# Small steps of the expert stage moved into the last soft-MoE batch, and expert products in two fp16 parts

## The chip, the cores and the metric

The kernel runs on one core of one Trainium2 chip. The metric is the device time of one execution in microseconds, lower is better. Before the change the three timed executions gave 988.62, 989.98 and 989.97 us, median 989.97.

## What is computed

The reference is a block of four layers on x, 4 batches of 256 tokens of 256 channels (1024 tokens, eight tiles of 128). Each layer adds its result to x. A top-k mask feeds a feed-forward layer, a ternary one follows, then a GRU over 256 time steps feeds a soft mixture of 16 experts with 128 slots each, and at last a block attention feeds a top-2 mixture of 8 experts. The change touches the end:

```python
x = x + soft_moe(gru(cond, x))                         # this sum is x3 below
# conditioning of the last layer, per batch
blocks = x.reshape(B, 8, 32, D).sum(axis=2)            # 8 block sums
keys = blocks @ Wk.T ; keys = keys / rms(keys) * rms_weight
attn = softmax(keys @ cond[1])
x_in = layernorm(x + (attn @ blocks) @ Wo.T) * ln_gamma + ln_beta
# top-2 experts, per token
logits = clip(x_in @ gate_w.T, -50, 50); top 2, softmax over them
out = x_in @ W.T + sum over the two experts of weight * (sparse matrix of the expert) @ x_in
x = x + out
```

The sparse matrix of each of the 8 experts is built dense in the GRU stage, so the last step is one product of each token tile with `w_cat`, 256 x 2304 (W and eight experts), and a weighted sum of its nine pieces of 256 columns.

## The kernel before

The program is a sequence of stages with a block boundary between them at which the engines meet: top-k, the two feed-forward layers, `phase_gru` (L815), `phase_soft_moe` (L1116) and `phase_experts` (L1723). Inside a stage every engine has its own queue of instructions, in an order written out by hand, and engines wait for each other by semaphores. A queue is strictly in order.

**GRU stage.** 256 time steps of about 1.63 us, each a round of TensorE (L961), ScalarE (L1031 to L1038) and VectorE (L1091 to L1098). Beside it POOL makes values and TensorE multiplies them (L1006) into the dense form of the expert matrices; ScalarE's `sparse_out` (L1020, its instruction L1026) copies each finished half, 128 x 256, from PSUM into `w_cat` in fp32, 16 times in all. The base matrix W is loaded into `w_cat` by SP.

**Soft MoE.** For each of four batches the products are cut in four quarters q of four experts. On TensorE the steps are `slots_in` (L1274; its matmul is L1285), `sums` (L1289), `transposes` (L1260, matmul L1271), `hidden` (L1304, L1317), `slots_out` (L1321, L1330 and L1335) and `mix` (L1339, L1347). Between the steps of batch b stand the logits of batch b+1 (`ahead`), so in the last batch, b = 3, these places are empty. ScalarE and VectorE copy results out of PSUM (`in_`, `copy_t`, `out_`), apply GELU, invert the sums (`invert`, L1605) and scale (`divide`, L1613). `result` (L1625) adds a batch to the tokens; the tokens are then x3.

**Expert stage.** It starts when all of the soft MoE has ended. First come seven loads on SP (L1786), masks on POOL, and then one chain over all four batches at once: block sums on TensorE (L1814), keys (L1819), their squares, root and score (L1874 to L1901), softmax over blocks (L1879, L1904 to L1910), attended sum (L1915, L1917), projection (L1828, L1834), layer norm of eight tiles on VectorE (L1923 to L1941), transposes (L1851), scale and shift of the channels on ScalarE and VectorE (L1884, L1937), router products (L1839) and the top-2 gates on VectorE (L1947 to L1969). After the router TensorE makes the main products (L1868), five PSUM banks per tile, all fp32:

```python
for c in range(KC):
    t = pe.matmul(bank[3 + n][:, 0:w], y_chan[:, i, c, :], k.w_cat[:, c, n * 2 * D:n * 2 * D + w], start=(c == 0), stop=(c == KC - 1))
```

VectorE takes the nine pieces of a tile one after the other (L1979 for the first, L1982 for eight more); each waits for the one before by a semaphore, and a bank may be written again by the next tile when its pieces have been taken. SP sends a finished tile out (L1789).

## Time and profile before

| | |
|---|---|
| timed executions, us | 988.62, 989.98, 989.97; median 989.97 |
| profiled execution, us | 985.78 |
| its span, us | 984.0 |
| mean granted TensorE clock | 0.728 |
| TensorE busy | 860.5 us, 87% |
| VectorE busy | 558.6 us, 57% |
| ScalarE busy | 380.3 us, 39% |
| POOL busy | 220.3 us, 22% |

All rows shown are of one profiled execution. Its own time is 985.78 us, the span from first to last instruction is 984.0. Times in rows are microseconds from the start of the span. PE is TensorE, PEld its weight loads, DVE VectorE, ACT ScalarE, POOL GpSimd, SP the engine that issues transfers. The granted clock is a share of 2.4 GHz; 0.5 is 1.2 GHz. The GRU stage ends at 649 us, the soft MoE at 882.7, the expert stage's main products run from 917.5 to 981.

### The profile page before, as it was taken

The page shows a single profiled execution, that of the slowest core. Times are in us where ns is not written, and L with a number is a line of the kernel's source. Part 1 is how long each engine was busy: PE and PEld are TensorE (multiplying, and loading weights), DVE is VectorE, ACT ScalarE, POOL GpSimd, SP SyncE. Part 2 cuts the span into 40 slices and gives each one's busy share as a digit, 9 for nine tenths or more (in the row PEclk, how much of TensorE's full clock was granted, in tenths as well). Part 3 has the DMA queues.
Part 4 walks back from the last instruction along what each step waited for, and adds up shares of the span by engine and source line. Part 5 has one row for each costly group of instructions (what it writes and reads, how often), then busy time and mean ns, then how long its engine had stood idle before and what let it go on. Part 6 is the DMA issues. An engine that isn't in the chain of part 4 may idle for free. (4 is left out here: it accounts for less than half of the span.)

```text
span 984.0 us, 31953 instructions
## 1 busy us (share of the span) xinstructions
PE 860.5 (87%) x13121; PEld 632.1 (64%) x13121; DVE 558.6 (57%) x2074; ACT 380.3 (39%) x1608; POOL 220.3 (22%) x400
## 2 busy tenths in 40 slices
PE   0888778749999999999999999965999999785998
PEld 0776655527888877778888878642565756463644
DVE  5899687645555544444444444456657574735655
ACT  3554656443333333333333333344353535422100
POOL 4000194003222466522222222233000000000000
PEclk9999798775555555555555555557999999995799
DMA  8400000000000000000000000020000000000000
GB/s 287 165 0 0 1 1 1 0 12 3 3 3 3 4 3 3 4 3 3 3 4 3 4 4 3 3 100 0 1 1 1 1 2 1 2 20 6 6 16 22
DMA packets 10606, 17.25 MB, mean 18 GB/s; under 512 B 2992, under 2 KB 8368, under 8 KB 10032
## 3 DMA queue, kind: packets, MB, share of 16 engines
q1 hardware_dynamic: 10480, 15.45, 4.8%
q8 instruction: 93, 1.52, 0.7%
q14 instruction: 33, 0.27, 0.1%
HBM read 14.40 MB, written 1.05 MB: 16 GB/s over the span
## 5 line engine op out<-in xcount | busy, mean ns | idle before, releaser
L961 PEld LDWEIGHTS psum<-parts,w_hh_parts 128*128 128x128 f16 x8192 | 240.8, 104 | 89.0 <-DVE parts L1094 89.0
L961 PE MATMUL psum<-parts,w_hh_parts 128*128 128x4 f16 (+1 forms) x8192 | 260.7, 168 | 3.5 <-DVE parts L1094 3.1
L880 POOL TENSOR_SCALAR values<-hot,gated_parts 128x256 f16<-128x256 f16 x256 | 123.3, 482 | 272.1 <-DVE parts L1098 247.4
L1006 PE MATMUL psum<-values,hot 128*128 128x256 f16 x512 | 169.7, 435 | 0.0
L1031 ACT ACTIVATE r_gate<-psum 128x8 f32<-128x8 f32 x256 | 46.6, 182 | 239.1 <-PE psum L961 239.1
L1091 DVE TENSOR_TENSOR_SCAN n_in<-r_gate,psum 128x24 f32<-128x24 f32 x256 | 52.1, 204 | 139.5 <-ACT r_gate L1031 139.5
L1094 DVE TENSOR_TENSOR_SCAN parts<-k_gate,steps 128x24 f16<-128x24 f32 x256 | 53.4, 208 | 82.4 <-ACT steps L1038 82.4
L931 PE MATMUL psum<-x_parts,w_ih_parts 128*128 128x64 f16 x576 | 90.1, 321 | 0.0
L1006 PEld LDWEIGHTS psum<-values,hot 128*128 128x128 f16 x512 | 75.5, 181 | 0.0
L1868 PE MATMUL psum<-w_cat,y_chan 128*128 128x512 f32 (+1 forms) x160 | 63.6, 560 | 0.0
L1036 ACT ACTIVATE k_gate<-psum 128x8 f32<-128x8 f32 x256 | 46.3, 181 | 37.4 <-PE psum L961 0.2
L334 PE MATMUL psum<-hit,ones_bf 128*128 128x64 bf16 x1024 | 48.7, 199 | 12.9 <-DVE hit L428 12.9
L1285 PE MATMUL psum<-hot,tok_w 128*128 128x512 f16 x192 | 46.0, 391 | 11.8 <-DVE tok_w L1569 6.9
L1038 ACT ACTIVATE steps<-n_in 128x8 f32<-128x8 f32 x256 | 53.0, 207 | 0.5 <-DVE n_in L1091 0.5
L1034 ACT ACTIVATE steps<-steps 128x8 f32<-128x8 f32 x255 | 52.7, 207 | 0.0
L334 PEld LDWEIGHTS psum<-hit,ones_bf 128*128 128x128 bf16 x1024 | 38.0, 101 | 22.3 <-DVE hit L428 16.9
L1868 PEld LDWEIGHTS psum<-w_cat,y_chan 128*128 128x128 f32 x160 | 31.0, 195 | 32.2 <-issue 24.8
L1098 DVE TENSOR_TENSOR parts<-steps,parts 128x8 f16<-128x8 f32 x255 | 44.8, 176 | 8.8
L1248 PE MATMUL psum<-mu_hi,x_chan 128*128 128x512 f16 x128 | 44.6, 399 | 4.9 <-DVE x_chan L1535 2.7
L1796 POOL MEMSET in_block<- 128x4 f32 x1 | 0.1, 102 | 210.4 <-POOLq L1126 210.4
L931 PEld LDWEIGHTS psum<-x_parts,w_ih_parts 128*128 128x128 f16 x576 | 46.6, 133 | 0.0
L1095 DVE TENSOR_TENSOR_SCAN steps<-k_gate,steps 128x24 f32<-128x24 f32 x256 | 46.5, 182 | 0.0
(329 smaller groups left out, 1345.2 us busy)
## 6 DMA issues: line engine op xcount, KB each, us to landing
w<-in_w_dram SPq DMA_DIRECT2D x2, 1024.0 KB, 11.1
mu_unit<-in_mu_dram SPq DMA_DIRECT2D x1, 2048.0 KB, 14.5
bw<-in_bw_dram SPq DMA_DIRECT2D x2, 1024.0 KB, 18.0
moe_w<-in_moe_w_dram SPq DMA_DIRECT2D x2, 1024.0 KB, 5.9
x_tok<-in_x_dram SPq DMA_DIRECT2D x4, 256.0 KB, 3.4
x_chan<-in_x_chan_dram SPq DMA_DIRECT2D x1, 1024.0 KB, 8.6
out_dram<-acc SPq DMA_DIRECT2D x8, 128.0 KB, 1.7
w_ih<-in_w_ih_dram SPq DMA_DIRECT2D x1, 768.0 KB, 6.7
```

The source lines that it names most:

```text
L334: t = pe.matmul(bank[COUNT_BANK[b]][:, 0:TALLY], ones_bf[:, :], hit[:, b, n * TALLY:(n + 1) * TALLY], start=(n == 0), stop=(n == KC * S // ...
L880: pool.tensor_scalar(values[:, pair % RING, part, :], k.hot[:, 1, n, :], gated_parts[:, part, n, e:e + 1], 0.0, ALU.mult, ALU.add).then_in ...
L931: pe.matmul(gate(q, m, c), w_ih[:, u, c, m * P:(m + 1) * P], x_parts[:, v, c, :].rearrange("p (b t) -> p b t", b=B)[:, :, blk * BLK:(blk + ...
L961: return pe.matmul(out, w, state, start=False, stop=last, skip_group_check=True)
L1006: p = pe.matmul(bank[4 + c][:, 0:D], k.hot[:, 0, n, c * P:(c + 1) * P], values[:, pair % RING, part, :], start=(n == 0 and part == 0), sto ...
L1031: act.activation(r_gate[:, :, 2], bank[R_BANK[q]][:, j * GC:(j + 1) * GC], ACT.Sigmoid, scale=HSC ** -2).then_inc(s["r"], 1)
L1034: act.activation(steps[:, t, :, 1], steps[:, t, :, 2], ACT.Copy, scale=-1.0)
L1038: act.activation(steps[:, t, :, 0], n_in[:, :, 2], ACT.Tanh, scale=HSC ** -2).then_inc(s["n"], 1)
L1091: dve.tensor_tensor_scan(flat(n_in[:, :, :]), flat(r_gate[:, :, :]), bank[N_BANK[q]][:, 3 * j * GC:3 * (j + 1) * GC], 0.0, ALU.mult, ALU.a ...
L1094: dve.tensor_tensor_scan(flat(parts[:, :, :]), flat(k_gate[:, :, :]), flat(steps[:, t, :, :]), 0.0, ALU.mult, ALU.add).then_inc(s["hi"], 1)
L1095: dve.tensor_tensor_scan(flat(steps[:, t + 1, :, :]), flat(k_gate[:, :, :]), flat(steps[:, t, :, :]), 0.0, ALU.mult, ALU.add).then_inc(s[" ...
L1868: t = pe.matmul(bank[3 + n][:, 0:w], y_chan[:, i, c, :], k.w_cat[:, c, n * 2 * D:n * 2 * D + w], start=(c == 0), stop=(c == KC - 1))
```

## The change

The stages of the soft MoE and of the experts become one (`phase_moe_experts`), without a boundary between them. The batches form two groups, 0 to 2 and 3. The expert stage's small steps are written as functions of the group. Those of group 0 stand between the steps of the soft MoE's last batch on every engine; those of group 1 stand between the main products and accumulates of the first tiles. Tensors of the expert stage are laid over earlier ones (`w_ih`, `w_hh`, `mu_parts`, `x_chan`), and PSUM places are chosen anew. The seven loads and POOL's masks are issued early in the soft MoE. The projection multiplies with the attended sum broadcast over 128 columns and so needs no separate pick of the batch. All channel halves are now scaled by ScalarE.

The main products use two fp16 parts of each operand and three products (high x high, high x low, low x high). `w_cat` has two fp16 parts: ScalarE writes the high one, 16 new VectorE instructions (`sparse_lo`) in the GRU stage the low one, and POOL makes both parts of W at the end of the GRU stage. For the tokens ScalarE makes the high part, POOL the low one. The scales YSC and CSC are taken out in the gates and in the first accumulate.

The core of the diff:

```diff
-    k.w_cat = sb("w_cat", [P, KC, (1 + E3) * D])
+    k.w_cat = sb("w_cat", [P, 2, KC, (1 + E3) * D], F16)
...
+            pool.wait_ge(s["wcat"], 16)
+            pool.tensor_scalar(w_base[:, :, :], w_base[:, :, :], CSC, 0.0, ALU.mult, ALU.add).then_inc(s["base"], 1)
+            pool.wait_ge(s["base"], 1)
+            pool.tensor_copy(k.w_cat[:, 0, :, 0:D], w_base[:, :, :]).then_inc(s["base"], 1)
+            pool.wait_ge(s["base"], 2)
+            pool.tensor_tensor(k.w_cat[:, 1, :, 0:D], w_base[:, :, :], k.w_cat[:, 0, :, 0:D], ALU.subtract).then_inc(s["base"], 1)
...
+            def sparse_lo(e, c):
+                dve.wait_ge(s["sparse_hi"], 2 * e + c + 1)
+                piece = slice((e + 1) * D, (e + 2) * D)
+                dve.scalar_tensor_tensor(k.w_cat[:, 1, c, piece], bank[4 + c][:, 0:D], CSC / GSC, k.w_cat[:, 0, c, piece], ALU.mult, ALU.subtract).then_inc(s["sparse_out"], 1)
...
+                e, n = t // (2 * NSC), t % (2 * NSC)
+                if n < 2 and e:
+                    sparse_lo(e - 1, n)
...
+    GROUPS = (range(0, B - 1), range(B - 1, B))
...
+            def main(i, ns):
+                for n in ns:
...
+                    for c in range(KC):
+                        for p, (u, v) in enumerate(PAIRS):
+                            t = pe.matmul(bank[MAIN_BANK[n]][:, 0:w], y_parts[:, u, i, c, :], k.w_cat[:, v, c, n * 2 * D:n * 2 * D + w],
+                                          start=(c == 0 and p == 0), stop=(c == KC - 1 and p == 2))
```

TensorE's order in the last batch and after it (`conditioned` runs a step of group 0 in the last batch only):

```diff
                 slots_in(b, 0)
                 sums(b, 0)
+                conditioned(block_sums)
                 ahead(0)
                 transposes(b, 0)
                 transposes(b, 1)
+                conditioned(block_keys)
                 ahead(1)
...
                 hidden(b, 0)
+                conditioned(score_row)
                 ahead(2)
...
                 slots_in(b, 2)
+                conditioned(attention)
                 sums(b, 2)
                 hidden(b, 1)
                 slots_out(b, 0)
+                conditioned(project)
                 ahead(4)
                 ahead(5)
                 slots_in(b, 3)
...
                 mix(b, 0)
                 mix(b, 1)
+                conditioned(to_channels)
                 if more:
                     largest_row(b + 1)
                 slots_out(b, 3)
                 mix(b, 2)
+                conditioned(router)
                 if more:
                     largest_all(b + 1)
                 mix(b, 3)
+
+            main(0, (0, 1, 2))
+            block_sums(1)
+            main(0, (3, 4))
+            block_keys(1)
+            main(1, (0, 1, 2, 3))
+            score_row(1)
+            main(1, (4,))
+            main(2, (0, 1, 2))
+            attention(1)
+            main(2, (3, 4))
+            project(1)
+            main(3, range(5))
+            main(4, (0, 1, 2))
+            to_channels(1)
+            main(4, (3, 4))
+            main(5, (0, 1))
+            router(1)
+            main(5, (2, 3, 4))
+            main(6, range(5))
+            main(7, range(5))
```

ScalarE's order in the last batch:

```diff
                 in_(b, 0)
                 copy_t(b, 1)
                 copy_t(b, 3)
+                conditioned(key_squares)
+                conditioned(key_root)
                 in_(b, 1)
+                conditioned(row_exp)
+                if not more:
+                    copy_t(b, 5)
+                    copy_t(b, 7)
                 gelu(b, 0)
...
                 out_(b, 2)
+                conditioned(root)
+                conditioned(channels_out)
...
                 out_(b, 3)
+                conditioned(channels_hi)
```

VectorE's order; `stood` adds the projection to three tiles and takes their statistics and moments:

```diff
                 in_(b, 0)
                 invert(b, 0)
+                conditioned(copy_blocks)
...
                 copy_t(b, 2)
+                conditioned(key_dot)
                 in_(b, 1)
+                conditioned(key_score)
                 invert(b, 1)
                 divide(b, 0)
+                conditioned(row_shift)
...
                 copy_t(b, 6)
+                conditioned(row_attn)
                 in_(b, 2)
+                conditioned(attend)
                 invert(b, 2)
...
                 in_(b, 3)
+                stood((0, 1, 2))
                 invert(b, 3)
                 divide(b, 2)
                 out_(b, 1)
...
                 divide(b, 3)
                 out_(b, 2)
+                stood((3, 4, 5))
+                conditioned(variances)
+                conditioned(normalise)
...
+            gates(0)
+            copy_blocks(1)
+            gates_done(0)
+            accumulate(0, (0, 1, 2, 3))
+            key_dot(1)
+            accumulate(0, (4, 5, 6, 7))
+            key_score(1)
+            accumulate(0, (8,))
+            accumulate(1, (0, 1, 2, 3))
+            row_shift(1)
+            accumulate(1, (4, 5, 6, 7, 8))
+            row_attn(1)
+            accumulate(2, (0, 1, 2, 3, 4, 5))
+            attend(1)
+            accumulate(2, (6, 7, 8))
+            accumulate(3, (0, 1))
...
+            accumulate(3, (2, 3, 4, 5, 6, 7, 8))
+            normalise(1)
+            accumulate(4, range(E3 + 1))
+            accumulate(5, range(E3 + 1))
+            gates(1)
+            accumulate(6, (0,))
+            gates_done(1)
+            accumulate(6, range(1, E3 + 1))
+            accumulate(7, range(E3 + 1))
```

Between `accumulate(3, (0, 1))` and the rest of tile 3 stand the shifts, statistics, moments and variances of tiles 6 and 7.

## Rows read from the trace of the kernel before

**Rows 1.** The chain that ended last: start us, us, engine, line, instructions

```profile
883.76 4.66 PE psum L1814 x32
...
893.00 1.28 ACT L1879
...
917.61 62.59 PE psum L1868 x156
...
981.40 0.48 DVE acc L1982
```

**Rows 2.** Windows of the two stages: us, busy per engine, granted clock, DMA

```profile
882.20:917.50 35.30, 22.82 (x101) 18.11 (x101) 16.12 (x60) 10.10 (x18) 1.65 (x6) 0.56 0.06 17
917.50:984.00 66.50, 63.55 (x161) 30.90 (x161) 38.31 (x91) 0.21 (x1) 0.00 (x0) 0.98 0.05 16
```

**Rows 3.** The main products by form: count | busy us, mean ns | idle

```profile
L1868 PE MATMUL psum<-w_cat,y_chan 128*128 128x512 f32 x128 | 57.8, 605 | 0.0
```

**Rows 4.** Timeline of fp16 products at 2.4 GHz: start, us, engine, line

```profile
860.84 2.76 PE L1285 MATMUL psum<-hot,tok_w 128*128 128x512 f16 x12
...
870.24 5.41 PE L1347 MATMUL psum<-slot_out,mu_unit 128*128 128x256 f16 x48
...
876.77 5.41 PE L1347 MATMUL psum<-slot_out,mu_unit 128*128 128x256 f16 x48
```

**Rows 5.** Timeline: five accumulates in a row on VectorE

```profile
925.12 2.83 DVE L1982 SCALAR_TENSOR_TENSOR acc<-psum,gate,acc 128x256 f32<-128x256 f32 x5 [0.46 <-DVE acc L1982]
```

**Rows 6.** Timeline of the last batch's waits, TensorE and VectorE

```profile
846.59 1.05 PE L1271 MATMUL psum<-ident_half,hot 128*128 128x128 f16 x16 [2.69 <-DVE mu_unit L1591]
...
863.64 0.69 DVE L1598 COPY slot_in<-psum 128x512 f32<-128x512 f32 x1 [0.19 <-PE psum L1285]
...
866.09 0.36 DVE L1613 TENSOR_TENSOR hid<-psum,den 128x256 f32<-128x256 f32 x1
...
866.60 1.09 PE L1317 MATMUL psum<-slot_in,moe_w 128*64 128x128 f32 x16 [0.16 <-DVE hid L1613]
...
869.04 0.39 PE L1330 MATMUL psum<-b_parts,pick_e 48*128 48x256 f16 x4 [1.35 <-DVE slot_out L1618]
```

**Rows 7.** Windows of 2 us: busy per engine and granted clock

```profile
844.00:846.00 2.00, 0.00 (x0) 0.00 (x0) 2.00 (x3) 1.02 (x1) 0.00 (x0) 1.00 0.01 4
...
884.00:886.00 2.00, 2.00 (x20) 2.00 (x20) 0.00 (x0) 0.00 (x0) 0.78 (x2) 1.00 0.93 278
886.00:888.00 2.00, 2.00 (x13) 2.00 (x13) 0.00 (x0) 0.00 (x0) 0.00 (x0) 0.59 0.19 30
...
920.00:922.00 2.00, 2.00 (x5) 0.91 (x4) 1.52 (x9) 0.21 (x1) 0.00 (x0) 0.88 0.00 0
```

**Rows 8.** Timeline of small steps on VectorE and ScalarE

```profile
900.10 3.32 DVE L1923 TENSOR_TENSOR y<-psum,x_tok 128x256 f32<-128x256 f32 x8 [1.31 <-PE psum L1834]
903.33 2.70 DVE L1926 BATCH_NORM_STATS2 stats<-y 128x6 f32<-128x256 f32 x8
...
907.29 1.06 DVE L1941 TENSOR_SCALAR y<-y,mv,rstd 128x256 f32<-128x256 f32 x3
...
908.48 1.31 ACT L1884 ACTIVATE y_chan<-psum,beta,gamma 128x128 f32<-128x128 f32 x3 [1.47 <-PE psum L1851]
...
917.65 0.23 DVE L1950 TENSOR_SCALAR logits<-psum 128x64 f32<-128x64 f32 x1 [1.87 <-PE psum L1839]
...
921.18 0.17 DVE L1963 TENSOR_SCALAR gap<-gap 128x8 f32<-128x8 f32 x1 [0.28 <-ACT gap L1886]
...
922.48 0.42 DVE L1979 TENSOR_TENSOR acc<-psum,x_tok 128x256 f32<-128x256 f32 x1
```

**Rows 9.** Timeline: end of the GRU stage

```profile
647.95 0.20 DVE L1091 TENSOR_TENSOR_SCAN n_in<-r_gate,psum 128x24 f32<-128x24 f32 x1 [0.59 <-ACT r_gate L1031]
...
648.34 0.66 ACT L1026 ACTIVATE w_cat<-psum 128x256 f32<-128x256 f32 x2
...
649.26 0.31 POOL L1191 MEMSET b<- 112x256 f32 x1 [9.49 <-POOLq L828]
```

More of the change, by code:

```diff
@@ L43 @@
 GSC = 512.0
+YSC = 16.0
+CSC = 64.0
 class Chain:
@@ new lines, in phase_moe_experts @@
+        pri = sb("pri", [P, E3])
+        pri_i = sb("pri_i", [P, E3], I32)
+        best = sb("best", [P, 2, NT])
+        mark = sb("mark", [P, NT, E3])
+        first = sb("first", [P, NT])
+        pick = sb("pick", [P, 2, NT, E3])
+        gap = sb("gap", [P, 4, NT])
+        gate = sb("gate", [P, NT, E3])
+        x = {n: k.sem("ex_" + n) for n in
+             ("load query up iota inb blk blkc key ksq ksd sd score srow shift erow attn attb att proj y var stat agg rstd norm yt yc yhi ylo "
+              "logit dve gap_in egap main acc").split()}
@@ new lines, in block_keys, with score_row @@
+            def block_keys(g):
+                nb = NB * len(GROUPS[g])
+                pe.wait_ge(x["load"], 16 * 7)
+                pe.wait_ge(x["blkc"], g + 1)
+                for c in range(KC):
+                    t = pe.matmul(bank[KEY_BANK[g]][0:nb, 0:D], blocks[:, c, 0:nb], wk[:, c, :], start=(c == 0), stop=(c == KC - 1))
+                t.then_inc(x["key"], 1)
+            def score_row(g):
+                nb = NB * len(GROUPS[g])
+                pe.wait_ge(x["score"], g + 1)
+                pe.matmul(bank[BLK_BANK[g]][0:1, 0:nb], kstat[0:nb, 3:4], k.ident[0:nb, 0:nb], start=True, stop=True).then_inc(x["srow"], 1)
@@ new lines, in attention, with project @@
+            def attention(g):
+                nb = NB * len(GROUPS[g])
+                pe.wait_ge(x["attn"], g + 1)
+                pe.matmul(bank[KEY_BANK[g]][:, D:D + nb], k.ones[0:1, :], row[:, 3, 0:nb], start=True, stop=True).then_inc(x["attb"], 1)
+            def project(g):
+                pe.wait_ge(x["att"], g + 1)
+                for n, b in enumerate(GROUPS[g]):
+                    at, lo = PROJ_AT[b]
+                    for c in range(KC):
+                        t = pe.matmul(bank[at][:, lo:lo + D], attended[:, c, n:n + 1].broadcast_to([P, P]), wo[:, c, :], start=(c == 0), stop=(c == KC - 1))
+                    t.then_inc(x["proj"], 1)
@@ L1376, in ahead, with conditioned @@
                         logits(b + 1, g)
+                def conditioned(step):
+                    if not more:
+                        step(0)
                 if b:
@@ L1505, in _, with conditioned @@
                 more = b + 1 < B
+                def conditioned(step):
+                    if not more:
+                        step(0)
                 in_(b, 0)
@@ L1527, in _ @@
                         exp_hi(b + 1, q)
+            gap_exp(0)
+            key_squares(1)
+            key_root(1)
+            row_exp(1)
+            root(1)
+            channels_out(1)
+            channels_hi(1)
+            gap_exp(1)
         @block.vector
@@ new lines, in accumulate @@
+            def accumulate(i, ms):
+                dst = acc[:, i % 3, :]
+                for m in ms:
+                    if m == 0 and i >= 3:
+                        dve.wait_ge(s_out[i % 3], 16 * (i // 3))
+                    dve.wait_ge(x["main"], 5 * i + m // 2 + 1)
+                    part = bank[MAIN_BANK[m // 2]][:, m % 2 * D:(m % 2 + 1) * D]
+                    if m == 0:
+                        t = dve.scalar_tensor_tensor(dst, part, 1.0 / (YSC * CSC), x3[:, i, :], ALU.mult, ALU.add)
+                    else:
+                        dve.wait_ge(x["acc"], (E3 + 1) * i + m)
+                        t = dve.scalar_tensor_tensor(dst, part, gate[:, i, m - 1:m], dst, ALU.mult, ALU.add)
+                    t.then_inc(x["acc"], 1)
@@ L1676, in ahead, with conditioned, stood @@
                         drain(b + 1, g)
+                def conditioned(step):
+                    if not more:
+                        step(0)
+                def stood(which):
+                    if not more:
+                        for i in which:
+                            shifted_tile(i)
+                        for i in which:
+                            tile_stats(i)
+                        for i in which:
+                            tile_moments(i)
                 in_(b, 0)
                 invert(b, 0)
+                conditioned(copy_blocks)
                 ahead(0)
```

489 lines of the change are left out of this document (244 added, 245 removed).

## The prediction

> **What bounds the kernel now.** I read the chain that ended last first. It runs back from the last accumulate at 981.4 us through 62.6 us of TensorE's main products (L1868) and then through a string of small steps on every engine down to L1814 at 883.8 us [rows 1]; the reader is to see that nothing before that string is in question. The windows of the two stages say what kind of time this is [rows 2]: in the 35.3 us between the last mix of the soft MoE (882.2) and the first main product (917.5) no engine is the bound, since TensorE is busy 22.8 us at a clock of 0.56, VectorE 16.1 and ScalarE 10.1; it is a serial chain. In the 66.5 us after it TensorE is busy 63.6 us at 0.98 and VectorE 38.3, so TensorE sets the pace. Third, the timeline of the last soft-MoE batch (839 to 882 us), because the change fills that batch: TensorE is nearly always busy there, and the few gaps are [rows 6].
>
> Profiled execution: 985.78 us, that is a span of 984.0 and 1.8 around it; the median of the three timed runs is 989.97, 4.2 more. I take the difference of spans and subtract it from the median.
>
> **Part 1, products in two fp16 parts.** Each fp32 product is two instructions; 128 of width 512 and 32 of width 256 belong to eight tiles [rows 3], and 62.59 us for 156 of them [rows 1] is 7.7 us for a tile in the steady part. After, each is three fp16 instructions. At 2.4 GHz twelve fp16 instructions of 512 columns take 2.76 us with the last one's tail of 0.38, so 0.2155 each, and 48 of 256 columns 5.41, so 0.11 each [rows 4]. A tile has 24 of the first and 6 of the second: 5.83 us, eight tiles 46.6. TensorE also gets the fourth batch's steps: 16 fp32 instructions with 4 or 8 columns at 0.10 (20 in 2.00 us at full clock, [rows 7]) = 1.6, eight fp32 of 256 columns at 0.21 = 1.7, transposes and two tiny ones about 1.4. TensorE needs 51.3 us for the main stage.
>
> **Part 2, who is the bound then.** VectorE keeps nine accumulates per tile, each waiting for the one before. Five in a row take 2.83 us [rows 5]: four starts of 0.59 and a last one of 0.48. Nine are 8 x 0.59 + 0.48 = 5.2 us, 41.6 for eight tiles (the first of a tile becomes a scalar_tensor_tensor as well, 0.48 for 0.42). On the same queue now stand the small steps of the fourth batch, between groups of accumulates. By rows: top-2 gates, about 13 chained operations, 3.1 us for six tiles (917.65 to 920.9 for eight, [rows 8]) and 2.8 for two; closing the gates 1.3 each (921.18 to 922.48, [rows 8]); shift by the projection, statistics and moments of two tiles 2.0 (0.41 and 0.34 each, [rows 8]); reciprocal and two normalisations 1.05 (three in 1.06, [rows 8]); key products, score, row maximum, row normalisation and the attended sum 2.6 together by the nearest small operations, 0.17 to 0.42 each with gaps of 0.04.
>
> So, counted from the end of mix of batch 3: TensorE does three groups of tile 0 (3.9) and the block sums (0.9) while VectorE makes the first gates (3.6 with the result), copy of blocks 0.25, gates closed 1.3: VectorE starts to accumulate 6.3 us in. Then 41.6 + small steps 9.7 + about 0.1 for each of nine places where the accumulate chain is broken, 0.9 = **58.5 us**. TensorE's 51.3 fits under that, so **VectorE is the bound of the new main stage**. The output transfer's tail is as before, 984.0 - 981.9 = 2.1: 60.6 us from the end of mix to the end of the span. Before: 984.0 - 882.2 = 101.8 (mix ends with [rows 4]'s last row at 882.18). Gain 41.2.
>
> **Part 3, what the last batch pays.** The steps of batches 0 to 2 stand in its hand-written order; their data (results of batch 2, at 841 us) are there. I followed TensorE's shift from step to step.
> - block_sums, 24 instructions at 0.10 to 0.107 = 2.6 us, goes into the gap of 2.69 us before the third transposes [rows 6]; block_keys, four of 0.21, comes after it uncovered: +0.9.
> - key_squares, square root, exponential stand on ScalarE with a table load of 1.28 us ahead of each new function (one of them in [rows 1]); VectorE's key_score waits for the root before `invert` and `divide`, ScalarE's row_exp before copy_t(5). The half of the transposes that wait for these copies start later: slots_in(2) is at +1.7. attention adds 0.35: +2.0.
> - project, 12 fp32 instructions of 256 columns, 2.6 us, with TensorE without a gap here: +4.6.
> - `stood((0, 1, 2))` on VectorE is queued behind in_(3), which waits for TensorE, and ahead of invert(3) and divide(2), for which hidden(3) waits. It is 3 x (0.41 + 0.34 + 0.08) + gaps = 2.6 us [rows 8]. Before, divide(2) started 2.45 us after in_(3) (863.64, 866.09) and TensorE went on right after (866.60, [rows 6]); there is no cover: +7.2. out_(1) and slots_out(2) keep their distance, 869.04 before [rows 6].
> - `stood((3, 4, 5))` is covered by mix 0 and 1 (5.41 us, [rows 4]), but VectorE has out_(2) first and then 2.6 + variance, root, reciprocal 0.7, so the first normalised tile comes at mix's end + 0.4 and six of them at 0.35 bind to_channels: +2.5, makes +9.7.
> - twelve activations of channels_out at 0.43 [rows 8] are 5.0 us, covered by slots_out(3) and mix(2); router, 24 instructions at 0.107: +2.5, makes **+12.2**. The removed block boundary (0.6 us from 882.2 to the first operation of POOL) is in part 2's difference.
>
> **Part 4, elsewhere.** In the GRU stage 16 sparse_lo (0.48 us by [rows 5]) go into VectorE's wait of 0.59 per step [rows 9]; price if not hidden, between 0 and 16 x 0.5 = 8 us; I take 0, as 0.48 is under 0.59. The last two follow ScalarE's pair (648.34 + 0.66, [rows 9]) at the end: +0.5. POOL's three passes over w_base, four times a 256-column POOL operation or under 4 us, lie in its 9.49 us of idle [rows 9]. Seven more loads on SP are issued in the soft MoE's first microseconds and block nothing behind them; the loads now sit far ahead of their use. POOL's subtracts of y (0.8 each, six before the tile that needs them at 5.8 each) are hidden; if they weren't, 0.8 once.
>
> **Sum.** -41.2 + 12.2 + 0.5 = -28.5: span 955.5, this execution 957.3, against the median 989.97 - 28.5 = **961.5 us**.
>
> **Rivals.**
> A. *TensorE's clock falls in the last batch.* For: it fell to 1.2 GHz (0.59 in the window 886 to 888) while TensorE was busy all the time, but with fp32 instructions of 4 columns after a gap; and it was back only 2.8 us after the main products began (0.88 in 920 to 922) [rows 7]. The new batch has block sums and router of that kind and gaps of 2.6 and 1.5 us with little between. Against: the batch had a gap of 2.7 us with no TensorE work at all (844 to 846) and kept 1.00 [rows 7]. One fall costs 1.4 us (2.8 us at half clock), on the router 2.5 more; one or two of them +1.5 to +5.5: 963 to 967, 964.5 the middle. The Trainium skill (TensorE: Matmul & The Clock Gate, Part 1) has the low clock as the default state that activity releases; by that rule alone the router's stretch would run at 1.2 GHz and the sum be 964.
> B. *The order by hand binds.* TensorE and VectorE wait for each other in turn, at attention, project and to_channels; then up to TensorE's 4.7 us of small steps add to VectorE's 58.5 instead of lying under it: 963 to 966.
> C. *The last batch pays less*, as VectorE and ScalarE have time there and part of `stood` and of the key chain falls into waits that I counted twice, or gates of fewer columns are shorter: 3 to 5 us less, 957.
> D. *Slower than before*: the main products stay at 1.2 GHz, because they wait on VectorE in small pieces. At half clock TensorE needs 102.6 us instead of 58.5: 44 us more, 1005.6. It decides from where about two thirds of the main stage run at the low clock (28.5 + 7.2 of slack out of 51.3). Against: before, the clock stayed 1.00 in that stage with waits between products [rows 2].
> E. *It does not overlap*: a step of the batch waits for something that comes at the end only, and the chain of 35 us is only moved; left is part 1 without VectorE's bound, 8 x 1.9 = 15 at most, less what the batch pays: 985, no change.
>
> **How the numbers follow.** Forecast 0.47 (958.5 to 963.5), A 0.22, B 0.14, C 0.12, D 0.02, E 0.03. The range takes in the forecast, A and B to 967.5 and most of C: 955.5 to 967.5; D, E, both faults at once and the rest of C are left out. About 0.2% (2 us) is what a measurement can tell. Faster 0.95, same 0.02, slower 0.03.
>
> **What would show it.** The first main product at about 894.9 us in the new trace; TensorE idle 2.5 us before hidden(3), ended by VectorE's divide; in the main stage VectorE busy without gaps and TensorE waiting for accumulates; granted clock 1.00 from 880 on; fp16 products 0.215 apart. Wrong would be: a main stage paced by TensorE, a clock of 0.5 in windows after 870, a start of main later than 897, or a GRU stage longer by more than 1 us.

## The result and the profile after

| | before | after |
|---|---|---|
| median of the timed runs | 989.3 us (988.62 to 989.98, 4 runs) | 956.82 us (955.89 to 957.87, 4 runs) |
| ratio | | 0.9672, 95% interval 0.9655 to 0.9689 |
| profiled execution, its span | 985.78, 984.0 | 957.87, 956.1 |

Forecast were 961.5 us and a change of spans of -28.5. The spans differ by -27.9, the medians by -32.5. So the sum of the steps came out within a microsecond of the spans, though its two large terms missed by 2.4 and 2.7 us in opposite directions; the forecast of the median stood 4.7 us too high.

The page of the kernel after, busy time per engine:

```profile
PE 842.6 (88%) x13213; PEld 622.6 (65%) x13213; DVE 562.8 (59%) x2112; ACT 390.9 (41%) x1635; POOL 228.6 (24%) x413
```

The two stages of [rows 2] are now the last batch of the soft MoE with the small steps inside it, and one stage of main products. Windows of these two (us, busy per engine, granted clock, DMA share, GB/s):

```profile
840.75:898.15 57.40, 52.62 (x449) 38.34 (x450) 31.73 (x71) 26.68 (x53) 3.81 (x6) 0.91 0.00 1
898.15:954.00 55.85, 51.84 (x272) 26.59 (x270) 44.68 (x134) 9.01 (x18) 1.30 (x2) 0.99 0.05 17
```

The serial stretch with TensorE two thirds busy at 0.56 of its clock is gone. In the second row VectorE is busy 44.68 of 55.85 us and TensorE 51.84: both are close to full, and the busy share alone doesn't say which of them sets the pace. The chain that ended last does. These are its links in that stage (start, us, engine, line, instructions; L1530 are the main products, L1496 `project`, L2017 and L2014 the accumulates, L1944 the attended sum):

```profile
898.15 4.09 PE psum L1530 x18
...
905.96 1.42 PE psum L1530 x6
907.41 0.50 DVE w_hh L2017
...
919.26 0.18 DVE attended L1944
919.49 1.13 PE psum L1496 x4
920.62 9.72 PE psum L1530 x48
...
936.11 2.62 PE psum L1530 x12
938.75 0.50 DVE w_hh L2017
...
953.49 0.48 DVE w_hh L2017
```

The chain changes engines: TensorE from 898.15 to 907.41 and from 919.49 to 938.75, 28.5 us together, VectorE in the rest. No single engine bounds the stage; they hand the pace to each other, the last time from VectorE to TensorE at `project` of the fourth batch (L1496) and back at 938.75.

The last batch is where the change is paid. TensorE's timeline in it (start, us, engine, line, operation, count, idle before and what ended it):

```profile
840.75 2.75 PE L1394 MATMUL psum<-hot,tok_w 128*128 128x512 f16 x12 [1.64 <-issue]
...
844.20 2.84 PE L1469 MATMUL psum<-in_block,x_tok 128*128 128x4 f32 x24
846.90 1.59 PE L1380 MATMUL psum<-ident_half,hot 128*128 128x128 f16 x16
848.42 1.90 PE L1477 MATMUL psum<-w_ih,blocks 128*24 128x256 f32 x4
...
864.99 2.86 PE L1496 MATMUL psum<-w_ih,attended 128*128 128x256 f32 x12
...
875.44 1.09 PE L1426 MATMUL psum<-slot_in,moe_w 128*64 128x128 f32 x16 [2.16 <-DVE hid L1889]
877.88 0.57 PE L1439 MATMUL psum<-b_parts,pick_e 48*128 48x256 f16 x4 [1.35 <-DVE slot_out L1894]
878.25 1.92 PE L1444 MATMUL psum<-moe_w,hid_t 64*128 64x256 f32 x8
880.10 6.02 PE L1456 MATMUL psum<-slot_out,mu_unit 128*128 128x256 f16 x48
...
888.68 2.79 PE L1456 MATMUL psum<-slot_out,mu_unit 128*128 128x256 f16 x24
891.31 2.74 PE L1513 MATMUL psum<-gate_w,mu_lo 128*128 128x8 f32 x24
893.91 4.24 PE L1456 MATMUL psum<-slot_out,mu_unit 128*128 128x256 f16 x24
```

Counted from the batch's first slots_in (839.38 before, 840.75 after), each step that both kernels have starts later by:

| step | forecast | measured | what it is |
|---|---|---|---|
| slots_in of quarter 1 | +0.9 | +2.5 | block sums in the gap as forecast; then a clock fall |
| slots_in of quarter 2 | +1.7 | +2.5 | the key chain costs nothing more |
| slots_in of quarter 3 | +4.6, with `project` | +5.5 | `project` 2.7 |
| hidden of quarter 3 | +7.2 | +7.5 | 2.16 idle, ended by `divide` |
| mix of quarters 0 and 1, start | | +8.5 | a second clock fall, 1.0 of its 1.6 |
| slots_out of quarter 3 | +9.7 | +10.5 | `to_channels` 1.4, and the second fall's last 0.6 in mix |
| end of mix of quarter 3 | +12.2 | +14.6 | router 2.6, a third clock fall 1.45 |

Same product, two durations: 24 of mix take 2.79 us at 888.68 and 4.24 at 893.91. Windows of 2 us show the granted clock around the three places (the columns of [rows 7]):

```profile
844.00:846.00 2.00, 2.00 (x22) 1.80 (x18) 1.97 (x5) 0.13 (x1) 0.00 (x0) 1.00 0.00 0
846.00:848.00 2.00, 2.00 (x24) 2.00 (x24) 1.58 (x3) 0.00 (x0) 0.00 (x0) 0.81 0.00 0
848.00:850.00 2.00, 2.00 (x9) 0.71 (x7) 0.44 (x1) 1.02 (x1) 0.00 (x0) 0.50 0.00 0
...
876.00:878.00 2.00, 0.65 (x12) 0.41 (x10) 1.46 (x3) 0.99 (x3) 0.00 (x0) 0.99 0.00 0
878.00:880.00 2.00, 2.00 (x12) 1.22 (x8) 0.16 (x1) 0.69 (x2) 0.00 (x0) 0.50 0.00 0
...
894.00:896.00 2.00, 2.00 (x16) 1.58 (x15) 0.38 (x1) 1.05 (x1) 2.00 (x4) 0.76 0.00 0
896.00:898.00 2.00, 2.00 (x12) 1.38 (x10) 0.11 (x1) 0.00 (x0) 0.18 (x1) 0.50 0.00 0
```

Three falls to 1.2 GHz: right behind the block sums, behind two waits of 2.16 and 1.35 us, and right behind the router. In the first and the third TensorE is busy for the whole 2 us of every window.

The balance, from the batch's start to the end of the span: 144.6 us before (839.38 to 984.0), 115.35 after (840.75 to 956.1), -29.3. Of it the batch pays +14.6, and the distance from the end of mix to the end of the span goes from 101.8 (882.2 to 984.0) to 57.95 (898.15 to 956.1), -43.9. Forecast were +12.2 and -41.2. The batch starts 1.4 later than before, but 1.8 of lateness is there already at the GRU's first step (229.79 against 227.95). Counted from that step, the span goes from 756.1 to 726.35 us, -29.7: that the whole spans differ by just 27.9, so near to the forecast's 28.5, is in part the chance of this late start.

### The profile page after: what moved, and what is told of

The parts are those of the page before. It is cut to its first block and busy times, and to the rows that moved or that the text cites. A ratio compares the mean times of both kernels' runs of the same rounds, so it can differ in the third digit from the quotient of the medians.

```text
span 956.1 us, 32209 instructions
## 1 busy us (share of the span) xinstructions
PE 842.6 (88%) x13213; PEld 622.6 (65%) x13213; DVE 562.8 (59%) x2112; ACT 390.9 (41%) x1635; POOL 228.6 (24%) x413
## 3 DMA queue, kind: packets, MB, share of 16 engines
HBM read 14.39 MB, written 1.05 MB: 16 GB/s over the span
## 5 line engine op out<-in xcount | busy, mean ns | idle before, releaser
L1331 POOL TENSOR_TENSOR x_chan<-mu_lo,x_chan 128x256 f16<-128x256 f32 x8 | 5.1, 669 | 251.5 <-ACT x_chan L1730 251.5
L1530 PE MATMUL psum<-w_cat,x_chan 128*128 128x512 f16 (+1 forms) x240 | 48.3, 359 | 0.0
L1456 PE MATMUL psum<-slot_out,mu_unit 128*128 128x256 f16 x384 | 46.0, 280 | 0.0
```

The lines of the kernel that those rows point to most:

```text
L1456: t = pe.matmul(bank[6 + j][:, 0:D], expl_t[:, u, e, j * P:(j + 1) * P], slot_out[:, v, e, :], start=(e == 0 and n == 0), stop=(e == E2 - ...
L1530: t = pe.matmul(bank[MAIN_BANK[n]][:, 0:w], y_parts[:, u, i, c, :], k.w_cat[:, v, c, n * 2 * D:n * 2 * D + w], start=(c == 0 and p == 0), ...
```

## The experiments

Theories, as they stood after the result. **T**: overlap brings most, fp16 parts the rest; the main stage then goes by VectorE's chained accumulates, and the batch pays for `stood((0, 1, 2))` ahead of `divide` and for the clock falls. Against it stood that TensorE alone bounds the main stage (**TE**), that the waits of 2.16 and 1.35 us would be there anyway (**W**), and that the 4 us between forecast and result come out of the change (**S**). Runs 1 to 4, 5 to 8 and 9 to 11 each shared their runs of the kernel before: medians 988.21, 987.23 and 987.88 us. Positions are given from the GRU's first recurrent product, as its start differs between executions; the last mix stands for the last single product of mix. Runs 5 to 11 are set against run 1 across such sets, in which the kernel before differs by up to 1.0 us, so a difference of a microsecond says nothing there by itself. Beside the medians stand therefore the starts of the last accumulate in the traces: 723.9 in run 1, 720.3 in run 2, 720.4 in run 3.

**1. The changed kernel again**, no edit.

> The changed kernel once more, as the yardstick for the three kernels beside it. Theory (the last batch pays 14.5 us, the main stage is paced by VectorE, the rest of the program is as before): median 956 to 958 us, ratio 0.967, main products start at 897 to 899 us of the span and the last accumulate ends 56 us later. Rival (the 32.5 us gained in the medians come partly from the stages before the GRU ends, since the profiled run of before was 3.5 us quicker than its other runs): the same median, but then the start of the GRU stage moves by 2 us or more between executions of the same kernel.

956.82 us (956.17 to 958.79, 4 runs), ratio 0.968 [0.9662, 0.9699], span 955.4. The last mix starts 668.1 us after the GRU's start, as in the first trace (667.9). Here the gain of medians is 31.4 us.

**2. `stood` ahead of `in_(3)`.** In the kernel after, VectorE waits for TensorE ahead of `in_(3)`, and `stood((0, 1, 2))` is queued behind it:

```profile
870.48 0.69 DVE L1874 COPY slot_in<-psum 128x512 f32<-128x512 f32 x1 [2.87 <-PE psum L1394]
```

Now it stands in that wait, and no longer ahead of the inversion and `divide(2)`.

```diff
+                stood((0, 1, 2))
...
-                stood((0, 1, 2))
```

> stood((0, 1, 2)) stands ahead of in_(b, 3) on VectorE instead of behind it. Theory (it is queued in front of the division for which TensorE's hidden(3) waits, while VectorE stood idle 2.9 us before in_(3)): TensorE's wait of 2.2 us before hidden(3) goes, so 2.2 us less; if the granted clock then does not fall to 0.5 at 878, another 1.7, so 2.2 to 3.9 us less than the changed kernel, 953 to 955. Rival (the wait only moves, in_(3) or the inversion comes later by as much): no change, within 0.5 us.

952.93 us (950.95 to 954.88, 4 runs), ratio 0.9635 [0.9612, 0.9657]: 3.9 less than run 1. TensorE's timeline and the clock behind it:

```profile
872.35 1.09 PE L1426 MATMUL psum<-slot_in,moe_w 128*64 128x128 f32 x16 [0.16 <-DVE hid L1889]
...
875.02 1.03 PE L1444 MATMUL psum<-moe_w,hid_t 64*128 64x256 f32 x8
875.98 5.41 PE L1456 MATMUL psum<-slot_out,mu_unit 128*128 128x256 f16 x48
```

The wait of 2.16 falls to 0.16, the one of 1.35 stays (ahead of the four products at 874.79), and with it alone the clock holds: eight slots_out products take 1.03 for 1.92, mix 5.41 for 6.02. That is 2.0 of waiting and 1.6 of clock; 0.6 are lost again at `to_channels` and 0.2 in the third fall, and the last mix starts at 664.9, 3.2 earlier than in run 1 and 3.0 than in the first trace. W falls for the first wait. The step "there is no cover" was right; `stood` cost 2.0 of waiting for the forecast's 2.6, and 1.6 more by the clock that hangs on it.

**3. Two sums in turn instead of one.** Odd and even accumulates go to two tiles, so that none waits for the one ahead of it; one addition per tile joins them (the first odd one, `m == 1`, starts the second sum; that line isn't shown).

```diff
-                        dve.wait_ge(x["acc"], (E3 + 1) * i + m)
-                        t = dve.scalar_tensor_tensor(dst, part, gate[:, i, m - 1:m], dst, ALU.mult, ALU.add)
+                        dve.wait_ge(x["acc"], (E3 + 1) * i + m - 1)
+                        own = odd[:, i % 2, :] if m % 2 else dst
+                        t = dve.scalar_tensor_tensor(own, part, gate[:, i, m - 1:m], own, ALU.mult, ALU.add)
...
+                    if m == E3:
+                        dve.wait_ge(x["acc"], (E3 + 1) * (i + 1))
+                        dve.tensor_tensor(dst, dst, odd[:, i % 2, :], ALU.add).then_inc(s["ones"], 1)
```

> VectorE keeps two running sums per tile (even and odd pieces) and adds them at the end, so an accumulate waits for the one before the last, not for the last. Theory (VectorE paces the main stage at 0.59 us per chained accumulate): the pitch falls to 0.40 to 0.42, nine and the final addition take 4.2 us for 5.2, TensorE becomes the bound with 5.83 a tile, and the end comes 2.5 to 3.5 us earlier: 953.5 to 954.5. Rival (TensorE paced it already): no change, or 0.5 us slower for eight more additions.

953.42 us (951.27 to 953.91, 4 runs), ratio 0.9635 [0.9618, 0.9653]: 3.4 less than run 1. Accumulates on VectorE's timeline, and TensorE over the main stage:

```profile
911.79 0.48 DVE L2023 SCALAR_TENSOR_TENSOR w_hh<-psum,gate,w_hh 128x256 f32<-128x256 f32 x1
912.18 0.48 DVE L2023 SCALAR_TENSOR_TENSOR junk<-psum,gate,junk 128x256 f32<-128x256 f32 x1
```

```profile
897.40:949.00 51.60, 51.51 (x274) 26.70 (x272) 42.90 (x140) 9.01 (x18) 1.30 (x2) 1.00 0.06 19
```

The starts are 0.39 apart for 0.59 in the chained form of [rows 5]. TensorE is busy 51.51 of 51.60 us: now it is the only bound, at the 51.3 that part 1 gave. So VectorE's chain had cost TensorE 1.6 us in the stage (53.1 in the first trace, from 897.94 to 951.03, for 51.5 here) and 1.8 at its end, where the last accumulates run behind the last product: 3.2 us from the start of the last main product (950.8) to the end of the last accumulate (953.98), 1.4 here (948.6 to 950.0). The Trainium skill (VectorE: DVE Perf Modes, The DRAIN you can't avoid) tells of eight tensor copies that took the same time with a semaphore behind each as with one behind the last. For these accumulates the rows differ, 0.20 us for each wait on the instruction right ahead, and the measurement decides.

**4. Products that keep TensorE busy in the waits**: 16 and 8 of 256 columns, to no use, ahead of the waits for `divide` and `out_`.

```diff
+                if not more:
+                    filler(16)
...
+                if not more:
+                    filler(8)
```

> Sixteen spare fp16 products of 256 columns before hidden(3) of the last batch and eight before slots_out(2), into a free half of PSUM bank 1; they change no result and fill TensorE's waits there. Theory (the fall of the granted clock to 0.5 at 878 to 881 us costs 1.7 us and comes from the two waits of 2.2 and 1.35 us before it): the clock stays 1.00 from 874 to 890 and the time is 1 to 1.7 us less, 955 to 956. Rival (the fall does not cost anything, as VectorE's steps bind there): within 0.4 us of the changed kernel.

954.44 us (953.39 to 955.48, 4 runs), ratio 0.9652 [0.9636, 0.9669]: 2.4 less than run 1, by work added.

```profile
872.57 1.92 PE L1536 MATMUL psum<-hot,ident_half 128*128 128x256 f16 x16
874.80 1.09 PE L1426 MATMUL psum<-slot_in,moe_w 128*64 128x128 f32 x16 [0.31 <-DVE hid L1897]
...
878.43 5.41 PE L1456 MATMUL psum<-slot_out,mu_unit 128*128 128x256 f16 x48
...
892.25 2.78 PE L1456 MATMUL psum<-slot_out,mu_unit 128*128 128x256 f16 x24
```

The data come no sooner, and still mix takes 5.41: the second fall hangs on TensorE's idle time. It is in all seven traces in which TensorE waits about 2.2 and 1.35 us at this place (the first one and runs 1, 3, 5, 7, 9 and 10), and in none of the five in which the first wait is gone or filled (runs 2, 4, 6, 8 and 11). The third fall is absent too (2.78 for the mix behind the router), although the filler stands 15 us ahead of it; that explains why the run gained more than expected, but not why the clock held there.

**5. One of three products.** The kernel leaves out the two products with a low part.

```diff
-                        for p, (u, v) in enumerate(PAIRS):
+                        for p, (u, v) in enumerate(PAIRS[:1]):
```

> Leaves out computation: the main products use the high parts only, one fp16 product of the three, so TensorE has 31 us less to do in the main stage. Theory (VectorE paces that stage): only VectorE's few waits for products go, 2 to 4 us less than the changed kernel, 953 to 955, and the accumulates keep their pitch of 0.59. Rival (TensorE paces it): 15 us less or more, under 942.

955.1 us (953.3 to 956.89, 2 runs), ratio 0.9676 [0.9637, 0.9715], 1.7 less than run 1 (last accumulate at 721.9, 2.0 earlier). TensorE has a third of the main products and the kernel hardly gains:

```profile
L1530 PEld LDWEIGHTS psum<-w_cat,x_chan 128*128 128x128 f16 x78 | 7.0, 113 | 28.3 <-DVE w_hh L2017 23.7 <-issue 2.7
```

The weight loads of the main products wait 23.7 us for accumulates. With TensorE out of the way, VectorE needs 54.1 us from the first main product to the end of the last accumulate (898.9 to 953.0). TE falls as the only bound. But VectorE isn't the only one either, as 56.0 with all products (897.94 to 953.98) is 1.9 more.

**6. Fp16 parts, steps behind the batch.** The small steps of batches 0 to 2 are taken out of the last batch and issued in one row behind it, on all engines.

```diff
-                    if not more:
-                        step(0)
...
+            for step in (block_sums, block_keys, score_row, attention, project, to_channels, router):
+                step(0)
```

> The small steps of batches 0 to 2 stand behind the last batch on every engine instead of inside it; fp16 products and the steps of batch 3 among the accumulates stay. Theory (the overlap pays): the batch takes 14.5 us less, the chain of steps of about 32 us at 1.2 GHz comes back, so 16 to 20 us more than the changed kernel, 973 to 977. Rival (what is gained comes from the fp16 products and from the removed boundary): under 5 us more, below 962.

973.56 us (973.3 to 973.81, 2 runs), ratio 0.9863 [0.9829, 0.9896]: 16.7 more than run 1 (last accumulate at 741.9, 18.1 later). The removed boundary and the steps of batch 3 among the accumulates stay. Window from the last mix's start to the first main product:

```profile
881.10:911.20 30.10, 17.76 (x83) 15.04 (x81) 9.67 (x40) 12.61 (x28) 3.80 (x6) 0.63 0.00 1
```

The last mix starts 654.1 after the GRU's start, as in the kernel before (654.0), and the serial stretch with a clock of 0.63 is back.

One thing more in this trace bears on the first clock fall. The gap that the block sums fill is empty again, as in the kernel before, where it kept 1.00 ([rows 7]). Here the clock falls behind it (TensorE's timeline, then windows of 2 us):

```profile
844.97 1.86 PE L1380 MATMUL psum<-ident_half,hot 128*128 128x128 f16 x16 [2.65 <-DVE mu_unit L1869]
```

```profile
844.00:846.00 2.00, 1.03 (x11) 1.06 (x12) 0.82 (x2) 0.00 (x0) 0.00 (x0) 0.60 0.00 0
846.00:848.00 2.00, 2.00 (x12) 1.17 (x11) 0.69 (x1) 1.02 (x1) 0.00 (x0) 0.54 0.03 8
```

The transposes take 1.86 us for 1.05, and the next slots_in comes 8.84 us after the batch's first for 8.10. So the first fall needs no block sums, and the same gap has been followed by both clocks.

**7. Overlap, main products in fp32.** The parts of `w_cat` and of y are left out, `channels_hi` and sparse_lo with them.

```diff
-                        for p, (u, v) in enumerate(PAIRS):
-                            t = pe.matmul(bank[MAIN_BANK[n]][:, 0:w], y_parts[:, u, i, c, :], k.w_cat[:, v, c, n * 2 * D:n * 2 * D + w],
-                                          start=(c == 0 and p == 0), stop=(c == KC - 1 and p == 2))
+                        t = pe.matmul(bank[MAIN_BANK[n]][:, 0:w], y_chan[:, i, c, :], k.w_cat[:, c, n * 2 * D:n * 2 * D + w],
+                                      start=(c == 0), stop=(c == KC - 1))
```

> The main products in fp32 as before, all else of the change kept (w_cat and y in fp32, no low parts made by VectorE, ScalarE or POOL). Theory: TensorE needs 7.7 us a tile and becomes the bound over VectorE's 5.2, 10 to 13 us more than the changed kernel, 967 to 970. Rival (with VectorE as the bound and steps between, the kind of product matters little): 3 us more or less.

967.72 us (966.94 to 968.51, 2 runs), ratio 0.9803 [0.9769, 0.9838]: 10.9 more than run 1 (last accumulate at 736.4, 12.6 later). TensorE over the stage:

```profile
896.70:963.50 66.80, 66.80 (x194) 33.58 (x192) 44.16 (x132) 8.39 (x16) 0.00 (x0) 1.00 0.04 14
```

Here TensorE has no gap at all. The two halves of the change about add up: run 6 has the parts, without the overlap in the last batch, and gains 13.7 on the kernel before; run 7 has the overlap alone and gains 19.5, together 33.2 against the 31.4 of run 1. The 13.7 hold also what the removed boundary and the overlap of batch 3's steps bring.

**8. Edits 2 and 3 together.**

> stood((0, 1, 2)) ahead of in_(b, 3) and two running sums per tile, together. Theory: the two gains lie in different stages and add up, 4.7 to 7 us less than the changed kernel, 950 to 952. Rival (they share a bound): no more than the better of the two alone.

948.95 us (947.63 to 949.02, 4 runs), ratio 0.9609 [0.9583, 0.9635]: 7.9 less than run 1, where the two alone gave 3.9 and 3.4 (last accumulate at 717.5, 6.4 earlier, for 3.5 and 3.4). They act at different places and about add. This is the fastest kernel of the study.

**9. The router woven into mix.** The router's 24 products stand between those of the last mix, two to three, instead of ahead of it.

```diff
+                        if woven is not None:
+                            next(woven, None)
+                            next(woven, None)
```

> In the last batch the 24 router instructions (fp32, 8 columns) stand between the products of mix(3), two ahead of every three of them, instead of in one row ahead of it; all else is the changed kernel. Theory (the row of 2.7 us with 8 columns each is what the granted clock's fall at 894 to 897 follows, and mix(3) at 1.2 GHz takes 4.24 us for 2.79): with the row broken up the clock stays 1.00 and the main products start 1.4 to 1.9 us earlier, 955 to 955.5. Rival (the fall follows the mixture all the same, or the time before it): the clock falls in the same place, time within 0.5 us.

958.6 us (957.99 to 959.91, 4 runs), ratio 0.971 [0.9692, 0.9728]: 1.8 more than run 1, a miss (last accumulate at 726.6, 2.8 later). TensorE in this kernel, and the clock:

```profile
888.76 0.93 PE L1459 MATMUL psum<-slot_out,mu_unit 128*128 128x256 f16 x7
891.05 0.58 PE L1514 MATMUL psum<-gate_w,mu_lo 128*128 128x8 f32 x4 [1.37 <-DVE slot_out L1904]
```

```profile
892.00:894.00 2.00, 2.00 (x18) 1.95 (x19) 0.00 (x0) 1.20 (x1) 2.00 (x4) 0.78 0.00 0
894.00:896.00 2.00, 2.00 (x13) 1.75 (x13) 0.48 (x1) 0.00 (x0) 0.32 (x1) 0.50 0.00 0
```

The clock falls all the same, and a wait of 1.37 us appears ahead of it that was not there: the router in one row had covered the chain on ScalarE and VectorE to the slot_out that the last mix reads. Because of this wait the run does not tell whether the narrow products alone bring the fall. The row looked like a cost and was a cover.

**10. Gates ahead of `result`.** VectorE makes the gates of batches 0 to 2 before the end of the last mix.

```diff
+                conditioned(gates)
...
-            gates(0)
-            copy_blocks(1)
...
+            copy_blocks(1)
```

> VectorE makes the gates of batches 0 to 2 while TensorE makes mix(3), ahead of result(3), and the copy of the fourth batch's block sums stands behind the first four accumulates. Theory (VectorE is the bound of the main stage from its first accumulate on, and starts it 6.5 us after the end of mix): the first accumulate comes 4 us earlier and the end 1.5 to 4 us earlier, less than 4 as TensorE is busy 51.6 of the 56 us and becomes the bound: 953 to 955.3. Rival (TensorE's order binds, with the keys of the fourth batch coming later by the moved copy): no change or up to 1 us slower.

955.77 us (954.84 to 959.31, 4 runs), ratio 0.9687 [0.966, 0.9714]: 1.0 less than run 1, which the spread of the runs doesn't tell from nothing. The scaled accumulates begin at 898.91 instead of 904.92, and still the last one starts at 724.2, against 723.9 in run 1. TensorE over the main stage:

```profile
896.40:949.10 52.70, 51.65 (x275) 26.76 (x272) 39.86 (x118) 9.00 (x18) 1.29 (x2) 1.00 0.06 19
```

A lead of 6 us on VectorE is worth nothing, since TensorE hasn't the products ready: it has only 1 us of slack in that stage. That is the second half of the reading of the chain above.

**11. All four edits, block sums woven as well.** The edits of runs 2, 3, 9 and 10, and the block sums between the products of the sums and transposes.

> All together: stood((0, 1, 2)) early, two running sums, gates early, router woven into mix(3), and the 24 block-sum instructions (fp32, 4 columns) woven into sums and transposes of the last batch. Theory: beside the 7.9 us of the first two, the fall of the clock after the block sums (0.5 from 847.6 to 850.3) goes, worth about 1.5, and the one after the router, worth 1.5; the gates bring at most 1 more, as TensorE already binds: 944 to 947. Rival (TensorE is the bound and the falls are hidden under VectorE): 948 to 949, as the first two.

952.88 us (951.32 to 956.08, 4 runs), ratio 0.9659 [0.9633, 0.9686]: 3.9 more than run 8, a miss (last accumulate at 719.3, 1.8 later). Windows at the woven block sums and at the woven router:

```profile
846.00:848.00 2.00, 2.00 (x16) 2.00 (x16) 1.09 (x3) 0.00 (x0) 0.00 (x0) 0.50 0.00 0
848.00:850.00 2.00, 2.00 (x11) 0.91 (x9) 0.67 (x2) 1.02 (x1) 0.00 (x0) 0.50 0.00 0
850.00:852.00 2.00, 2.00 (x17) 1.54 (x16) 0.40 (x1) 0.00 (x0) 0.00 (x0) 0.50 0.00 0
...
892.00:894.00 2.00, 2.00 (x23) 1.92 (x22) 0.00 (x0) 0.70 (x1) 1.83 (x3) 1.00 0.00 0
```

With the block sums woven the first fall is longer (0.50 from 846 to 852), and slots_in of quarter 1 comes 12.8 us after the batch's first, for 10.6 in the kernel after; the third fall is absent. These are single traces. What sets the falls behind rows of narrow fp32 products is not told by these runs.

**12. The kernel before again**, in eight runs beside nine others of itself.

> The kernel before once more with a profile of its own, to settle why the medians differ by 31 to 32 us and the two profiled spans by 27.9. Theory (the execution profiled first, 985.78 us, was one of the quick ones in the stages before the GRU or at the start of the soft MoE, which no part of the change touches): the last mix and the end of the span keep their distance of 102.1 us (981.4 to 881.9 is 99.5 for the starts), and the difference to the first profile lies before 688 us. Rival (the tail of the kernel before, from the last mix on, varies by 3 us, and the first profile had it short): that distance comes out at 104 us or more.

985.55 us (984.51 to 987.28) against 985.76 (984.46 to 989.6), ratio 0.9996 [0.998, 1.0013]. Its last mix starts 653.9 after the GRU's start (654.0 in the first trace), and from there to the last accumulate's start it is 99.5 us in both. The kernel before had medians of 989.3, 988.2, 987.2, 987.9 and 985.8 in five sets of runs, and the GRU starts between 226.7 and 230.6 us in the traces of this study. From the GRU's first product to the end of the span it is 756.1 and 756.0 us in the two traces of the kernel before, and 726.35 and 726.5 in those of the kernel after. So S falls for the traced executions: the part that the change touches repeats to 0.2 us, and what differs lies ahead of it. The traces put the gain at 29.6 us and the medians of run 1 at 31.4. No execution of the kernel before near 988 or 990 us was traced, so where the rest of those lies is not shown.

## Why the prediction was right, and where it wasn't

**Part 1 held.** Fp16 products of 512 columns are 0.216 us apart, and TensorE has 51.51 us of work in the main stage (run 3) for 51.3. The 7.7 us for an fp32 tile do not follow from the 62.59 us for 156 that are given for it, which make 8.0; run 7 is nearer to it (66.8 us less the 4.7 of small steps are 7.8 a tile), and only rival E uses it.

**Part 2: the size of the stage was 2.7 too large, and its bound only half right.** From the end of mix to the last accumulate 55.8 us (898.15 to 953.98) instead of 58.5. The pitch of 0.59 and the claim that the accumulates matter held (run 3), as did that TensorE would not set the pace alone (run 5). The first accumulate came at 904.38, 6.2 in for 6.3. The 52.2 from there on were 49.6, in three terms. The accumulates take 40.3 for 41.6, as the first of a tile waits for none and a tile takes 5.03 (929.46 to 934.49). The small steps, with the places where they break the chain, were put at 10.6 and leave 7.0 by subtraction: those that don't wait for the accumulate ahead start 0.40 after it and not at its end. And 2.3 of waiting were put at nothing: "VectorE busy without gaps" was wrong, since it waits 1.03, 0.78 and 0.23 us for products (the longest at 921.0) and 0.28 for ScalarE, besides 1.44 for the block sums ahead of the first accumulate, and TensorE carries half of the chain (28.5 of 55.8). That is rival B's mechanism, but not its price, as the taking of turns stayed under the forecast's 58.5.

**Part 3: +14.6 for +12.2, two misses that partly cancel.** The steps themselves were over-costed: without the three falls (1.6, 1.6 and 1.45) the batch would pay 9.95. The key chain was put at 0.8 and took nothing, `stood` 2.0 for 2.6, `to_channels` and what goes with it 1.4 for 2.5 (+8.5 to +10.5 less the 0.6 of clock in mix); block sums, `project` and router were right to 0.1. `stood((0, 1, 2))` ahead of `divide` was read rightly from the order of VectorE's queue (run 2). The step that failed is "granted clock 1.00 from 880 on", with the weight of 0.22 on rival A: the clock fell three times, 4.65 us. The argument against A was the gap at 844 to 846 that kept 1.00 in [rows 7]; the change fills just that gap with block sums, and behind them the clock falls. But it falls there with the gap empty too (run 6), so the argument leaned on one trace, and neither block sums nor gap is shown as the cause. The price of one fall, 1.4, was near each of the three. The 2.4 that this part missed and the 2.7 of part 2 nearly cancel, so the sum of -28.5 was near by luck, and not because each term was. The Trainium skill (TensorE: Matmul & The Clock Gate, Part 1) holds the low clock for the default that activity releases. The second fall agrees, as it comes behind 3.5 us of waits and goes away with filler (run 4). What the prediction drew from the rule, that the router's own stretch would run at 1.2 GHz, does not follow from it, as TensorE is active there, and did not come: 24 in 2.74 us at full clock. The mix behind it paid.

**Part 4 held at its places.** The GRU takes 420.0 us before and 420.2 after from its first to its last product, so sparse_lo is hidden; its last pair adds the 0.5 that was forecast. A microsecond less from the GRU's last product to the soft MoE's first slots_in (38.8 for 39.9) was not forecast. It is in all traces with fp16 parts but that of run 10 (40.5), and absent in run 7 (39.9). It goes with the clock and not with the parts: from 667 to 672 the granted clock is 0.66 in the kernel before and in runs 7 and 10, where products of 512 columns take 0.63 us, and 1.00 in the first trace after, where they take 0.38.

**The offset.** The prediction took the difference of spans from a median of three runs that stood 4.2 us over its own profiled execution. That execution's time less 28.5 gives 957.3, which is within 0.5 of the result. So the choice of the base put the forecast 4.7 too high; but the nearness of 957.3 is luck in part, as the medians fell by 31.4 to 32.5 and not by 28.5. That the 4.2 belonged to the stages ahead is likely and not shown (run 12). Of the rivals, A came true in mechanism and C in the number (957), for different reasons. D and E have nothing left: the clock was 0.99 in the main stage, and the overlap works (run 6).

**The signs.** Of the four signs of being wrong that the prediction names, two came and one came in half: clocks of 0.5 in windows after 870, main products later than 897 (897.94 for 894.9), and a main stage that TensorE paces for half of it. Only the GRU did as it should. The measured time lies inside the range, near its lower end, where rival C stood; the main path, overlap under a VectorE that is nearly the bound, was right, and the steady clock was not.

## What to carry to other kernels

Small serial steps pay when they move into a stage whose engines are busy anyway (16.7 us here by the medians); but on each engine put a moved step where that engine's queue waits anyway, and not between a result and the step for which another engine waits (run 2), since the wait costs itself and the clock after it. Before moving a row of work that looks like pure cost, see which chain on another engine it covers. And count traces from a point ahead of the change, as the start of the GRU lay anywhere from 226.7 to 230.6 us; a forecast for a profiled execution and one for a median are two forecasts.

## What the runs showed of the hardware

- TensorE's clock fell to 1.2 GHz right behind rows of 24 fp32 products with 4 or 8 columns, though TensorE was busy for the whole time (0.50 in 848 to 850 and 896 to 898). That the rows are the cause is not shown: in run 6 the first fall comes with no such row in the batch, behind a gap of 2.65 us, and in the kernel before a gap of 2.69 us at the same place kept 1.00. In runs 4 and 11 the fall at the router was absent. What decides it is open.
- Two waits of about 2.2 and 1.35 us with 1.1 us of products between them were followed by a fall in seven traces of seven; with the first wait gone or filled there was none in five (run 4).
- An accumulate of 128x256 from PSUM that waits for the one right ahead starts 0.59 us after it; one that waits for the last but one, 0.39 (run 3).
- 24 needless products of TensorE made the kernel 2.4 us faster (run 4): in the trace what follows them ran at full clock.
